# The value product of a windowed attention layer: two scaled fp16 halves of the values in place of three bfloat16 parts

**Profile.** How to read it: one execution, slowest core, us unless ns; L and a number is a source line. 1 busy time by engine, 2 the same in 40 slices (tenths; PEclk the granted TensorE clock), 3 DMA queues, 4 the chain that set the end, 5 groups by cost and what they waited for, 6 DMA issues and landing times.

```text
span 1043.5 us, 22443 instructions
## 1 busy us (share of the span) xinstructions
PE 979.5 (94%) x7897; PEld 818.9 (78%) x7897; DVE 834.8 (80%) x1640; ACT 598.8 (57%) x1888; POOL 487.2 (47%) x701
## 2 busy tenths in 40 slices
...
GB/s 212 229 135 173 94 56 135 42 159 26 143 34 110 90 58 143 41 160 22 133 47 95 106 42 158 35 165 3 127 74 82 119 42 159 39 125 2 42 21 21
DMA packets 81185, 96.45 MB, mean 92 GB/s; under 512 B 10264, under 2 KB 61872, under 8 KB 76976
## 3 DMA queue, kind: packets, MB, share of 16 engines
...
## 4 chain that ended last, share of the span: by engine, by line
PE 89%; DVE 5%; ACT 2%; issue 2%; DMA 1%; POOL 0%; SPq 0%; DVEq 0%; POOLq 0%; ACTq 0%
PE down L720 17%; PE gu L706 16%; PE gu L707 15%; PE turned L672 7%; PE pair L629 6%; PE turned L642 5%; PE turned L556 3%; PE pair L608 3%; PE turned L558 3%; PE turned L557 3%; PE pair L609 3%; PE pair L610 3%; PE turned L592 2%; PE turned L576 1%; PE turned L692 1%
## 5 line engine op out<-in xcount | busy, mean ns | idle before, releaser
L1103 POOL TENSOR_TENSOR hid_lo<-mlp_tmp,hid_hi 128x256 fp32r<-128x256 f32 x192 | 150.0, 785 | 230.4 <-ACT hid_hi L828 229.9
L795 ACT ACTIVATE prob<-prob,top 128x128 f32<-128x128 f32 x512 | 198.1, 391 | 0.0
L1094 POOL TENSOR_TENSOR prob<-prob,recip 128x512 f32<-128x512 f32 x128 | 138.6, 1083 | 96.8 <-DVE recip L941 96.6
L706 PE MATMUL gu<-x1t_hi,gate_q 128*128 128x256 f16 x768 | 180.6, 275 | 1.7 <-DVE x1t_lo L987 1.3
L707 PE MATMUL gu<-x1t_lo,gate_q 128*128 128x256 f16 x768 | 179.4, 274 | 0.0
L706 PE MATMUL gu<-x1t_hi,up_q 128*128 128x256 f16 x768 | 179.2, 274 | 0.0
L707 PE MATMUL gu<-x1t_lo,up_q 128*128 128x256 f16 x768 | 178.8, 273 | 0.0
L720 PE MATMUL down<-down_q,hid_hi 128*128 128x512 f32 x384 | 163.2, 425 | 0.3 <-POOL hid_lo L1103 0.3
L720 PE MATMUL down<-down_q,hid_lo 128*128 128x512 f32 x384 | 151.0, 393 | 0.0
L802 ACT ACTIVATE pt<-turned 128x512 f16<-128x512 f32 x128 | 75.8, 592 | 114.7 <-PE turned L642 114.5
L822 ACT ACTIVATE mlp_tmp<-gu,half_g 128x256 f32<-128x256 f32 x192 | 90.2, 470 | 80.4 <-PE gu L707 80.4
...
## 6 DMA issues: line engine op xcount, KB each, us to landing
...
q_bounce<-q_parts SPq DMA_DIRECT2D x128, 128.0 KB, 2.0
...
```

What stands on the lines that cost most here:

```text
L706: nc.tensor.matmul(gu[:, i % 2, u, :], w[:, i, c, :], x1t_hi[:, c, :], start=(c == 0), stop=False)
L795: last = nc.scalar.activation(prob_of[a][:, h, :], prob_of[a][:, h, :], ACT.Exp, bias=top[:, h:h + 1], accum_out=total_of[a][:, h:h + 1])
L1094: nc.gpsimd.tensor_tensor(p4, p4, recip_of[a][:, HQ * r:HQ * r + HQ].unsqueeze(2) .broadcast_to([P, HQ, P]), ALU.mult).then_inc(normalised ...
L1103: nc.gpsimd.tensor_tensor(hid_lo[:, i % HID, :], hid_t[:, i % 2, :], hid_hi[:, i % HID, :].bitcast(F32), ALU.subtract).then_inc(hid_split[ ...
```

**Old kernel.**

| | before |
|---|---|
| median of 3 runs | 1045.09 us (1045.09 to 1046.09) |
| the profiled execution | 1045.32 us, span 1043.5 us |
| TensorE matmul (PE) | 979.5 us, 94% of the span |
| VectorE (DVE) | 834.8 us, 80% |
| ScalarE (ACT) | 598.8 us, 57% |
| GpSimd (POOL) | 487.2 us, 47% |
| granted TensorE clock, mean | 0.972 |

**Reference program.**

```python
q, k, v = x @ Wq, x @ Wk, x @ Wv            # 16 heads of q, one head of k and of v
q, k = apply_rope(q, 16), apply_rope(k, 16)
allowed = (i - j >= 0) & (i - j < 128)
attn = softmax(where(allowed, q @ k.T * 32 ** -0.5, -1e9))
x = layernorm(x + (attn @ v) @ Wo + bo)
gate = silu((x @ f8(gate_w)) * gate_scale)
up = (x @ f8(up_w)) * up_scale
out = layernorm(x + ((gate * up) @ f8(down_w)) * down_scale)
```

**Patch.** The values of the tile before and the differences are put into one float32 tile (`v_pair`) and each is held as two fp16 halves instead of three bfloat16 parts, so that each of PV and PW multiplies three pairs of parts instead of five. fp16 needs a scale: ScalarE takes the sum of magnitudes of keys and values per partition (`KV`), a matmul with a broadcast weight sums it over the partitions in step `KT`, VectorE keeps the exponent bits alone and takes the reciprocal (`VB`), and ScalarE (`VH`) and VectorE (`VL`) write the halves with that scale. The bound undoes the scale where the result is read (`O2`, `O3`). GpSimd's `KV` shrinks from ten operations to two. The first score step also waits for VectorE's read of the sum. All order lists are new; the ones of TensorE and the core of the rest follow.

```diff
 ORDER = {
     "tensor": """
-        U.7:3 WO.0:2 KT:1 DN.4:3 PT.1.0:2 G.8:3 U.8:3 PT.1.1:2 DN.5:3 G.9:3 PT.1.2:2 DN.6:3 U.9:3 PT.1.3:2 G.10:3
-        U.10:3 PV.1:2 PW.1:2 G.11:3 S.0.0:1 WO.1:2 S.0.1:1 U.11:3 DN.7:3 X1T.0:2 DN.8:3 S.0.2:1 DN.9:3 X1T.1:2 DN.10:3
-        DN.11:3 S.0.3:1 G.0:2 U.0:2 G.1:2 U.1:2 S.1.0:1 PT.0.0:1 XT.0:0 G.2:2 U.2:2 DN.0:2 S.1.1:1 G.3:2 U.3:2 G.4:2
-        U.4:2 XT.1:0 PT.0.1:1 DN.1:2 DN.2:2 S.1.2:1 G.5:2 U.5:2 KV:0 PT.0.2:1 S.1.3:1 G.6:2 U.6:2 PT.0.3:1 DN.3:2
-        Q.0:0 Q.1:0 PV.0:1 PW.0:1 G.7:2
+        U.7:3 WO.0:2 DN.4:3 PT.1.0:2 G.8:3 U.8:3 PT.1.1:2 G.9:3 U.9:3 PT.1.2:2 DN.5:3 DN.6:3 PT.1.3:2 G.10:3 U.10:3
+        PV.1:2 KT:1 PW.1:2 S.0.0:1 G.11:3 WO.1:2 S.0.1:1 U.11:3 X1T.0:2 DN.7:3 DN.8:3 S.0.2:1 DN.9:3 X1T.1:2 DN.10:3
+        DN.11:3 S.0.3:1 G.0:2 U.0:2 PT.0.0:1 S.1.0:1 G.1:2 U.1:2 G.2:2 U.2:2 DN.0:2 S.1.1:1 G.3:2 XT.0:0 U.3:2 G.4:2
+        U.4:2 PT.0.1:1 S.1.2:1 DN.1:2 DN.2:2 G.5:2 U.5:2 PT.0.2:1 G.6:2 XT.1:0 S.1.3:1 U.6:2 DN.3:2 PT.0.3:1 Q.0:0
+        KV:0 Q.1:0 PV.0:1 PW.0:1 G.7:2
     """,
...
                 elif what == "KT":
                     wait(pe, k_split, g, 1)
                     wait(pe, q_turned, g, 2)
+                    wait(pe, v_summed, g, 1)
+                    nc.tensor.matmul(bank_a[:, TILES * P:TILES * P + 2], v_sum[:].broadcast_to([P, P]), v_weigh[:], start=True,
+                                     stop=True)
...
                     if r == 0:
                         wait(pe, kt_copied, g, 1)
+                        wait(pe, bits_done, g, 1)
...
-                        wait(pe, vd_split, g, 1)
+                        wait(pe, v_split, g, 1)
...
-                    terms = [(part, half) for half in range(2) for part in range(PARTS - half)]
+                    terms = [(v_hi, 0), (v_lo, 0), (v_hi, 1)]
                     for n, (part, half) in enumerate(terms):
-                        v = vd_parts[:, here, part, :] if of else v_parts[:, prev, part, :]
+                        v = part[:, int(of), a, :]
...
                 elif what == "KV":
                     wait(act, kv_read, g, 1)
-                    wait(act, pv_done, g, -1)
-                    nc.scalar.activation(v_parts[:, 2 * par:2 * par + 2, 0, :], v_f[:, 2 * par:2 * par + 2, :],
-                                         ACT.Copy).then_inc(v_hi_done[0], 1)
+                    nc.scalar.activation(v_pair[:].rearrange("p k a n -> p (k a) n"), v_f, ACT.Abs, scale=V_PART,
+                                         accum_out=v_sum[:]).then_inc(v_summed[0], 1)
+                elif what == "VH":
+                    wait(act, v_paired, g, 2)
+                    wait(act, scale_done, g, 1)
+                    wait(act, pv_done, g, 0)
+                    nc.scalar.activation(v_hi[:], v_pair[:], ACT.Copy, scale=v_scale[:, 0:1]).then_inc(v_hi_done[0], 1)
...
-                    nc.scalar.activation(o_hi[:], bank_d, ACT.Copy, scale=1 / P_SCALE).then_inc(o_hi_done[0], 1)
+                    nc.scalar.activation(o_hi[:], bank_d, ACT.Copy, scale=v_bound[:, par, 1:2]).then_inc(o_hi_done[0], 1)
...
+                elif what == "VB":
+
+                    wait(dve, kt_copied, g, 1)
+                    nc.vector.tensor_scalar(v_bits[:], bank_a[:, TILES * P:TILES * P + 2].bitcast(I32), EXPONENT, None,
+                                            ALU.bitwise_and).then_inc(bits_done[0], 1)
+                    wait(dve, bits_done, g, 1)
+                    nc.vector.tensor_tensor(v_bound[:, par, :], v_bits[:].bitcast(F32), v_floor[:],
+                                            ALU.max).then_inc(bound_done[0], 1)
+                    wait(dve, bound_done, g, 1)
+                    nc.vector.reciprocal(v_scale[:], v_bound[:, par, 0:1]).then_inc(scale_done[0], 1)
+                elif what == "VL":
+                    wait(dve, v_hi_done, g, 1)
+                    nc.vector.scalar_tensor_tensor(out=v_lo[:], in0=v_pair[:], scalar=v_scale[:, 0:1], in1=v_hi[:], op0=ALU.mult,
+                                                   op1=ALU.subtract).then_inc(v_split[0], 1)
...
                 elif what == "KV":
-                    wait(pool, v_hi_done, g, 1)
...
+                    wait(pool, v_summed, g, 1)
+                    before = v_f[:, 1:3, :] if par else v_f[:, 3::-3, :]
+                    nc.gpsimd.tensor_copy(v_pair[:, 0, :, :], before).then_inc(v_paired[0], 1)
+                    nc.gpsimd.tensor_tensor(v_pair[:, 1, :, :], v_f[:, 2 * par:2 * par + 2, :], before,
+                                            ALU.subtract).then_inc(v_paired[0], 1)
```

More of the change, by code:

```diff
@@ L55 @@
 QE = HD // 4
-PARTS = 3
+V_PART = 2.0 ** -8
+V_ROOM = 2.0 ** -13
+EXPONENT = 0x7F800000
 P_SCALE = 2.0 ** 15
@@ L86 @@
     "tensor": """
[L87 to L90, removed]
@@ L91 @@
-        KV:2 S.1.3:1 PT.0.3:1 G.5:0 DN.2:0 Q.0:2 U.5:0 G.6:0 Q.1:2 PV.0:1 DN.3:0 PW.0:1 U.6:0 G.7:0
+        XT.0:0 XT.1:0 Z.0:0 Q.0:0 Q.1:0 KV:0 KT:0 Z.4:0 S.0.0:0 Z.3:0 S.0.1:0 S.0.2:0 PT.0.0:0 S.0.3:0 S.1.0:0 Z.6:0
+        PT.0.1:0 XT.0:1 S.1.1:0 XT.1:1 PT.0.2:0 S.1.2:0 S.1.3:0 KV:1 PT.0.3:0 Q.0:1 Q.1:1 PV.0:0 PW.0:0 WO.0:0
+        PT.1.0:0 Z.5:0 PT.1.1:0 Z.1:0 PT.1.2:0 KT:1 Z.2:0 PT.1.3:0 PV.1:0 PW.1:0 WO.1:0 S.0.0:1 X1T.0:0 X1T.1:0
+        S.0.1:1 G.0:0 U.0:0 S.0.2:1 G.1:0 S.0.3:1 U.1:0 XT.0:2 PT.0.0:1 S.1.0:1 G.2:0 U.2:0 PT.0.1:1 S.1.1:1 G.3:0
@@ L92 @@
+        U.3:0 XT.1:2 PT.0.2:1 DN.0:0 DN.1:0 S.1.2:1 KV:2 G.4:0 U.4:0 S.1.3:1 DN.2:0 G.5:0 PT.0.3:1 Q.0:2 U.5:0 G.6:0
+        Q.1:2 U.6:0 DN.3:0 PV.0:1 PW.0:1 G.7:0
     """,
     "scalar": """
-        SW.0:0 SW.1:0 XT.0:0 SW.2:0 W.0:0 W.1:0 XT.1:0 SW.3:0 QH.1:0 QH.0:0 W.2:0 W.3:0 SW.4:0 W.4:0 W.5:0 KH:0 W.6:0
-        KT:0 W.7:0 W.8:0 KV:0 S.0.0:0 W.9:0 W.10:0 S.0.1:0 E.0.0:0 S.0.2:0 E.0.1:0 PT.0.0:0 E.0.2:0 S.0.3:0 W.11:0
-        W.12:0 W.13:0 PT.0.1:0 S.1.0:0 E.0.3:0 S.1.1:0 XT.0:1 W.14:0 S.1.2:0 PT.0.2:0 E.1.0:0 S.1.3:0 XT.1:1 W.15:0
@@ L97 @@
[L97 to L101, removed]
@@ L102 @@
-        QH.0:2 KT:2 A1.7:0 W.33:0 PT.1.0:1 A1.8:0 W.34:0 B.6:0 PT.1.1:1 B.7:0 PT.1.2:1 W.35:0 B.8:0 PT.1.3:1 KV:2
-        A1.9:0 A1.10:0 B.9:0 O2.1:1 S.0.0:2
+        SW.0:0 SW.1:0 SW.2:0 SW.3:0 XT.0:0 W.0:0 XT.1:0 W.1:0 QH.0:0 W.2:0 W.3:0 W.4:0 QH.1:0 SW.4:0 KV:0 W.5:0 KH:0
+        W.6:0 KT:0 W.7:0 S.0.0:0 W.8:0 S.0.1:0 E.0.0:0 S.0.2:0 E.0.1:0 PT.0.0:0 S.0.3:0 W.9:0 E.0.2:0 W.10:0 S.1.0:0
+        XT.0:1 PT.0.1:0 S.1.1:0 W.11:0 E.0.3:0 XT.1:1 S.1.2:0 VH:0 E.1.0:0 W.12:0 PT.0.2:0 W.13:0 S.1.3:0 E.1.1:0
@@ new lines @@
+        PT.0.3:0 W.14:0 W.15:0 E.1.2:0 KV:1 O2.0:0 W.16:0 KH:1 E.1.3:0 QH.0:1 W.17:0 QH.1:1 W.18:0 W.19:0 PT.1.0:0
+        PT.1.1:0 PT.1.2:0 PT.1.3:0 W.20:0 KT:1 O2.1:0 W.21:0 S.0.0:1 X1T.0:0 W.22:0 W.23:0 W.24:0 X1T.1:0 E.0.0:1
+        S.0.1:1 A1.0:0 S.0.2:1 E.0.1:1 S.0.3:1 E.0.2:1 A1.1:0 PT.0.0:1 W.25:0 S.1.0:1 XT.0:2 B.0:0 PT.0.1:1 A1.2:0
+        B.1:0 S.1.1:1 E.0.3:1 XT.1:2 VH:1 W.26:0 B.2:0 A1.3:0 S.1.2:1 W.27:0 PT.0.2:1 E.1.0:1 E.1.1:1 S.1.3:1 A1.4:0
+        W.28:0 PT.0.3:1 E.1.2:1 B.3:0 B.4:0 W.29:0 A1.5:0 QH.1:2 W.30:0 QH.0:2 KH:2 A1.6:0 E.1.3:1 O2.0:1 KV:2 A1.7:0
@@ L104 @@
+        W.31:0 W.32:0 B.5:0 PT.1.0:1 W.33:0 W.34:0 B.6:0 PT.1.1:1 A1.8:0 W.35:0 PT.1.2:1 PT.1.3:1 B.7:0 A1.9:0 A1.10:0
+        B.8:0 KT:2 O2.1:1 S.0.0:2 E.0.0:2 B.9:0 S.0.1:2
     """,
     "vector": """
-        SW.0:0 SW.1:0 XT.0:0 WE.0:0 WE.1:0 WA.0:0 SW.2:0 XT.1:0 SW.3:0 WA.1:0 WE.2:0 Q.0:0 WA.2:0 Q.1:0 IN:0 WE.3:0
-        WA.3:0 WE.4:0 WA.4:0 SW.4:0 WE.5:0 WE.6:0 KV:0 KH:0 WA.5:0 WE.7:0 WA.6:0 WE.8:0 WE.9:0 WA.7:0 WA.8:0 S.0.0:0
-        WA.9:0 S.0.1:0 R.0.0:0 WE.10:0 S.0.2:0 WE.11:0 WA.10:0 R.0.1:0 PT.0.0:0 WE.12:0 PM.0.0:0 S.0.3:0 WA.11:0
@@ L109 @@
[L109 to L118, removed]
@@ L119 @@
-        WA.34:0 WE.35:0 A2.8:0 PT.1.2:1 PM.1.1:1 WA.35:0
+        SW.0:0 XT.0:0 SW.1:0 WE.0:0 WE.1:0 SW.2:0 XT.1:0 SW.3:0 WE.2:0 Q.0:0 WA.0:0 WE.3:0 IN:0 WA.1:0 Q.1:0 WA.2:0
+        KV:0 KH:0 WE.4:0 WA.3:0 WE.5:0 WE.6:0 WA.4:0 WA.5:0 VB:0 WA.6:0 WE.7:0 SW.4:0 WA.7:0 S.0.0:0 WE.8:0 S.0.1:0
+        R.0.0:0 WA.8:0 S.0.2:0 WE.9:0 R.0.1:0 PT.0.0:0 S.0.3:0 WE.10:0 WA.9:0 WA.10:0 R.0.2:0 S.1.0:0 WE.11:0 XT.0:1
+        PT.0.1:0 S.1.1:0 WE.12:0 XT.1:1 R.0.3:0 S.1.2:0 WA.11:0 WE.13:0 WA.12:0 PT.0.2:0 S.1.3:0 WE.14:0 VL:0 R.1.0:0
@@ new lines @@
+        PM.0.0:0 R.1.1:0 PM.0.1:0 PT.0.3:0 PM.0.2:0 PM.0.3:0 WA.13:0 KV:1 Q.0:1 R.1.2:0 WE.15:0 O3.0:0 WE.16:0 WA.14:0
+        WA.15:0 WA.16:0 WE.17:0 WA.17:0 WE.18:0 LN1.0:0 WE.19:0 KH:1 R.1.3:0 WA.18:0 PT.1.0:0 Q.1:1 WA.19:0 PT.1.1:0
+        PM.1.0:0 PT.1.2:0 PM.1.1:0 PM.1.2:0 PT.1.3:0 PM.1.3:0 LNS.0:0 O3.1:0 WE.20:0 WE.21:0 WE.22:0 VB:1 WA.20:0
+        LN2.0:0 WA.21:0 WE.23:0 LN1.1:0 LNS.1:0 S.0.0:1 LN2.1:0 WE.24:0 X1T.0:0 X1T.1:0 WA.22:0 WA.23:0 R.0.0:1
+        S.0.1:1 A1.0:0 WE.25:0 S.0.2:1 WA.24:0 A2.0:0 S.0.3:1 R.0.1:1 WE.26:0 A1.1:0 PT.0.0:1 A2.1:0 S.1.0:1 R.0.2:1
@@ new lines @@
+        XT.0:2 WA.25:0 A1.2:0 PT.0.1:1 A2.2:0 R.0.3:1 WE.27:0 S.1.1:1 XT.1:2 PM.0.0:1 A1.3:0 PM.0.1:1 S.1.2:1 WA.26:0
```

(65 more changed lines are left out.)

25 lines of the change are left out of this document (4 added, 21 removed).

**After the run.** Run time went up by 1.7%.

The changed kernel took 1063.2 us (median of 4 runs, 1061.23 to 1065.44) beside 1045.4 us for the kernel before: a ratio of 1.017, 95% interval 1.0149 to 1.0191. It is slower by 18 us, where 24 us less had been forecast. The profiled execution took 1063.03 us with a span of 1061.2 us and a mean granted clock of 0.973, as before (0.972); in the middle stretch the clock is 1.00 in both.

A forecast was written before the change was run, and what follows sets the result against it. TensorE was taken to bound the kernel: 1045 - 29 (value product) + 3 (scale's matmul) + 6 (first-score wait) = 1025 us, with 4 us allowed for the new order, so 1021 us, between 1012 and 1031 us.

The forecast's parts named there:

- Four rounds of matmuls less in each tile's value product: TensorE's value product: four rounds fewer of 0.23 us, 0.91 us for each of 32 tiles, saving 29 us.
- The scale's matmul: TensorE: one added two-column matmul in each of 16 groups, some 0.2 us each, costing 3 us in all.
- the wait for its read before the first score: First score matmul waits for VectorE's read of the sum, behind ScalarE's key copy: 0.4 us a group, 6 us.
- TensorE's time comes off one for one until a wait appears: TensorE, busy for all of the middle 700 us: time removed there comes off the run almost one for one.
- VectorE, busy for 577 of 700 us and gaining under 1 us a group, has slack: ScalarE and VectorE each gain under 1 us a group and have slack; no cost entered in the sum.
- GpSimd loses work that ended no wait of TensorE: GpSimd loses most of its value work, which ended no TensorE wait; no gain entered in the sum.
- The new order moves the start and the end: Start and end of the run, where TensorE idles most: 4 us allowed for the new order, 1025 to 1021 us.
- The one way to be slower that was named: Key copy, VectorE read and first score stall TensorE over 1.8 us a group; 2 us gives about 1048 us; slower: 0.04.

**Why the prediction was wrong.**

**The main cause.** VectorE rotates the keys of each group of 256 tokens (the rotary positions) in three small operations, and writes the low half of the attention output, which TensorE's output projection needs. The new order lists put the rotation directly in front of the low half, at a moment when GpSimd adds the output's bias. The rotation's last operation, 0.19 us when GpSimd is idle, lasts 2.27 us there, up to the end of GpSimd's 2.35 us addition, and TensorE idles 1.05 us in every group before the output projection. Making GpSimd's addition wait for the rotation, one wait and nothing else, took the kernel from 1063.2 to 1043.3 us; moving the rotation behind the low half instead gave 1045.4 us. Either way a group takes 58.97 us for 60.33.

**How the profile shows a collision of two engines.** VectorE's operation has nothing to wait for by its semaphores and is recorded as busy; what gives it away is its length, many times that of the same shape elsewhere, and an end within 0.04 us of the end of a GpSimd operation, twice in a row (515.05 and 515.01 us, 517.35 and 517.31 us). The Trainium skill, page "SBUF — State Buffer", section "Who interferes with whom", says that a VectorE instruction with two SBUF inputs contends with a GpSimd instruction that reads SBUF. It calls the port pair that the two engines share an exclusive lock, and says that issue order decides who blocks. By that rule the rotation, whose two inputs lie in SBUF and which begins 0.12 us behind the addition, waits, and the trace agrees (2.27 us for 0.19); the low half, which reads its product from PSUM and so has one large SBUF input, does not, and the trace agrees too (0.75 us in the middle of a 2.37 us addition).

**Step by step.** Each step of the prediction is told in a few words first.

- Four rounds of matmuls less in each tile's value product save 29 us, 1.8 us a group: right in kind, too large. The products of a group fell from 4.55 to 2.96 us, 1.59 us or 25 us in all.
- The scale's matmul costs 3 us and the wait for its read before the first score 6 us: too high. With the scale made constant, and its matmul, its read and the wait left out, a group took 0.25 us less, 4 us in 16 groups, and the kernel 1061.1 us; in the middle of the run TensorE did not wait at the first score at all. So the scale is not the loss.
- TensorE's time comes off one for one until a wait appears, and VectorE, busy for 577 of 700 us and gaining under 1 us a group, has slack: this is the step that failed. A new wait of TensorE for VectorE, other than for the scale, was put at nothing, and the runs showed one of 1.05 us in each group, before the output projection, which costs 1.3 us from start to start. The share of busy time says how much room an engine has, not when it is free. TensorE had no wait in the kernel before, but little to spare: the low half was done at 508.41 us and the output projection began at 508.64.
- GpSimd loses work that ended no wait of TensorE: true and beside the point. What GpSimd still does sets the length of VectorE's operations. VectorE's busy time rose by 67 us, 4.2 us a group, while the new steps need 13 us: the masks grew by 31 us and the rotation by 34, with the same operands, and some others shrank.
- The new order moves the start and the end, and may give 4 us: the order was treated as a detail, yet it decided the outcome. With the new arithmetic in the old order, the new steps put in, the kernel took 1034.6 us, 11 us less than before; so the order cost 28.6 us against that, 20 of them by the one collision. Even then the time is above the 1031 us that the prediction allowed at most: in that order the products gave 1.35 us a group, and the key transposes, the first score and the queries took 0.55 back.
- The one way to be slower that was named, a stall of TensorE of over 1.8 us a group in the chain of key copy, scale and first score, did not happen. TensorE's idle time came to about 1.4 us a group (16.5 us in 700), at two other places; the kernel was slower all the same, since the products gave less and steps without any wait grew too.

**What the forecast left out, in sum, per group:** the products gave 1.59 us; the output projection's wait took 1.3, the query steps 0.63, the key transposes and the first score 0.43, and small changes elsewhere 0.36: 1.13 us lost, 13.5 us in the 12 groups of the middle; nearly all of the rest of the 18 us was lost before the third group's output projection, which starts 3.8 us later than before. Of the 0.63, 0.36 was a wait for VectorE's read of the values, which stood behind two masks that GpSimd's query addition stretches to 2.38 us: reading the values first, with the rotation already behind the low half, took the kernel from 1045.4 to 1042.4 us, 0.23 us a group, since 0.13 came back in a later step. Of the 0.43, 0.20 was the scale's. The other 0.27 and 0.23, the 0.36 and the first groups' share were not taken apart.
